# A mixture of experts whose routing weights reach the partitions by a read of DRAM instead of a matmul

## The diff under test

The spreading matmul, its bank and its 0/1 matrix are gone. The routing weights (one part, not split) are transposed, stored to a DRAM tensor `comb_rows`, and read back for each pair with each expert's row of 2048 values repeated over 64 partitions: 1 MB of SBUF per pair, into two buffers. GpSimd multiplies the SiLU's result with them. VectorE multiplies this with the up product. The split of the expert weights goes from GpSimd to ScalarE (high) and VectorE (low), with four raw buffers, all asked for at the start, and three slots of split weights. Gate and up have two banks each, the down product runs three steps behind the up product, the loops are unrolled, and the residual is added by VectorE at the end instead of by 16 matmuls.

```diff
-        hi_lo = m.sb("hi_lo", [P, TILES, 2, MOE_E], F32R)
+        combT = m.sb("combT", [P, TILES // 2, P])
...
-            k.link(tt(sel[:, :, :], sel[:, :, :], inverse[:, :].unsqueeze(2).broadcast_to(wide), ALU.mult))
-            k.link(nc.vector.tensor_copy(hi_lo[:, :, 0, :], sel[:, :, :]))
-            tt(hi_lo[:, :, 1, :], sel[:, :, :], hi_lo[:, :, 0, :].bitcast(F32), ALU.subtract).then_inc(comb_ready, 1)
+            tt(sel[:, :, :], sel[:, :, :], inverse[:, :].unsqueeze(2).broadcast_to(wide), ALU.mult).then_inc(comb_ready, 1)
...
+        LAG, RING, SLOTS, RAWS = 3, 4, 3, 4
+        g_bank, u_bank = ([m.bank(f"{n}{i}") for i in range(2)] for n in ("g", "u"))
+        comb = m.sb("comb", [P, 2, TOKENS])
...
+            def load_weights(unit):
+                if unit >= RAWS:
+                    sp.wait_ge(w_ready, unit - RAWS + 1)
+                source = io["pairs"][:, W * (unit - 1):W * unit] if unit else io["shared"]
+                sp.dma_start(raw[:, unit % RAWS, :], source).then_inc(raw_loaded[unit % RAWS], 16)
+
+            def load_comb(pair):
+                if pair >= 2:
+                    sp.wait_ge(scaled_ready, (pair - 1) * NG)
+                for a in range(2):
+                    row = comb_rows[2 * pair + a:2 * pair + a + 1, :, :].rearrange("e t p -> e (t p)")
+                    sp.dma_start(comb[MOE_F * a:MOE_F * a + MOE_F, pair % 2, :], row.broadcast_to([MOE_F, TOKENS])).then_inc(comb_loaded[pair % 2], 16)
+
+            for unit in range(RAWS):
+                load_weights(unit)
+            sp.wait_ge(comb_kept, 2)
+            for odd in range(2):
+                sp.dma_start(comb_rows[:, odd:TILES:2, :], combT[MOE_E * odd:MOE_E * odd + MOE_E, :, :]).then_inc(rows_stored, 16)
+            sp.wait_ge(rows_stored, 32)
+            load_comb(0)
+            load_comb(1)
+            for pair in range(2, PAIRS):
+                load_comb(pair)
+                if pair + 2 < UNITS:
+                    load_weights(pair + 2)
...
         @block.gpsimd
-                    nc.gpsimd.tensor_tensor(w_hi[:, slot, :], raw[:, slot, :], one[:, :].broadcast_to([P, W]), ALU.mult).then_inc(w_hi_ready, 1)
-                    pool.wait_ge(w_hi_ready, pair + 1)
-                    return nc.gpsimd.tensor_tensor(w_lo[:, slot, :], raw[:, slot, :], w_hi[:, slot, :].bitcast(F32), ALU.subtract)
+            for n in range(NG, N):
+                pair, g = n // NG - 1, n % NG
+                if g == 0:
+                    pool.wait_ge(comb_loaded[pair % 2], 32 * (pair // 2 + 1))
+                pool.wait_ge(silu_ready, n + 1)
+                if n >= NG + 2:
+                    pool.wait_ge(hid_ready, n - 1)
+                nc.gpsimd.tensor_tensor(scaled[:, n % 2, :], gate[:, n % 2, :], comb[:, pair % 2, 512 * g:512 * g + 512], ALU.mult).then_inc(scaled_ready, 1)
...
         @block.tensor
-                        nc.tensor.matmul(c_bank[:, :], spread[:, slot, :, :].rearrange("p a f -> p (a f)"),
-                                         combT[:, 512 * g:512 * g + 512], start=True, stop=True).then_inc(c_ready, 1)
...
-                        nc.tensor.matmul(y_bank[g][:, P * i:P * i + P], x[:, 4 * g + i, :], ident[:, :], start=False, stop=False)
...
+            def up(n):
+                unit, g = n // NG, n % NG
+                hi, lo = (t[:, 512 * g:512 * g + 512] for t in (tok_hi, tok_lo))
+                if g == 0:
+                    pe.wait_ge(w_ready, unit + 1)
+                if n >= 2:
+                    pe.wait_ge(silu_ready, n - 1)
+                split_product(g_bank[n % 2][:, :], (unit % SLOTS, slice(0, P)), hi, lo, True, True).then_inc(g_ready, 1)
+                if n >= 2:
+                    pe.wait_ge(hid_ready, n - 1)
+                split_product(u_bank[n % 2][:, :], (unit % SLOTS, slice(P, 2 * P)), hi, lo, True, True).then_inc(u_ready, 1)
...
+            for n in range(1, N + LAG):
+                if n < N:
+                    up(n)
+                if n >= LAG:
+                    down(n - LAG)
...
         @block.scalar
+            def round_weights(unit):
+                act.wait_ge(raw_loaded[unit % RAWS], 16 * (unit // RAWS + 1))
+                if unit >= SLOTS:
+                    act.wait_ge(hid_used, (unit - SLOTS + 1) * NG)
+                nc.scalar.activation(w_hi[:, unit % SLOTS, :], raw[:, unit % RAWS, :], ACT.Copy).then_inc(w_hi_ready, 1)
...
+            for n in range(1, N + 1):
+                if n < N:
+                    silu(n)
+                high(n - 1)
+                if n % NG == 1 and 2 <= n // NG + 1 < UNITS:
+                    round_weights(n // NG + 1)
...
         @block.vector
-                        nc.vector.tensor_tensor(hid[:, n % 2, :], gu[:, n % 2, :], c_bank[:, :], ALU.mult).then_inc(hid_ready, 1)
...
+                nc.vector.tensor_tensor(hid[:, n % RING, :], gated, u_bank[n % 2][:, :], ALU.mult).then_inc(hid_ready, 1)
...
+            for n in range(N + 1):
+                if n < N:
+                    hidden(n)
+                if n:
+                    low(n - 1)
+                if n % NG == 2 and 2 <= n // NG + 1 < UNITS:
+                    weights_rest(n // NG + 1)
...
+    comb_rows = nc.dram_tensor("comb_rows", (MOE_E, TILES, P), F32, kind="Internal").ap()
```

More of the change, by code:

```diff
@@ L298 @@
         ffn=dict(wgT=[P, INTER], wuT=[P, INTER], wdT=[P, INTER // P, D], downT=[P, EXPERTS], up=[P, E_CHUNKS, D]),
-        gating=dict(gate_w=[P, MOE_E], bias=[P, MOE_E], half_id=[P, MOE_E]))
+        gating=dict(gate_w=[P, MOE_E], bias=[P, MOE_E]))
     def __init__(self, m, io):
@@ L1039, in _, with expert_ffn @@
             statistics(TILES // T - 1, T - 1)
-def expert_ffn(nc, io, x, stats, xnT, ident, eps, out, early):
+def expert_ffn(nc, io, x, stats, xnT, ident, eps, out, early, comb_rows):
     with ExitStack() as keep:
-        mk = Memory(nc, keep, "f1")
-        combT = mk.sb("combT", [P, TOKENS], F32R)
-        gate_w, bias, half_id = (early.tensors["gating"][n] for n in ("gate_w", "bias", "half_id"))
+        gate_w, bias = (early.tensors["gating"][n] for n in ("gate_w", "bias"))
         m = Memory(nc, keep, "f1g")
@@ L1055, in expert_ffn @@
         total, inverse = m.sb("total", [P, TILES]), m.sb("inverse", [P, TILES])
[L1056 to L1088, removed]
+        chain, logits_ready, score_ready, comb_ready, comb_turned, comb_kept = (
+            m.sem(n) for n in ("chain", "logits_ready", "score_ready", "comb_ready", "comb_turned", "comb_kept"))
         def gate_vector(dve):
@@ L1394, in program @@
-def program(nc, io, out):
+            tt(sel[:, :, :], sel[:, :, :], inverse[:, :].unsqueeze(2).broadcast_to(wide), ALU.mult).then_inc(comb_ready, 1)
+        m = Memory(nc, keep, "f1e")
+        W = 3 * P
+        NG = TOKENS // 512
+        UNITS = 1 + PAIRS
+        N = UNITS * NG
+        LAG, RING, SLOTS, RAWS = 3, 4, 3, 4
+        g_bank, u_bank = ([m.bank(f"{n}{i}") for i in range(2)] for n in ("g", "u"))
+        y_bank = [m.bank(f"y{i}") for i in range(NG)]
+        norm = Norm(nc, m, x, xnT, ident, eps, stats, banks=[g_bank[0], u_bank[0]])
@@ new lines, in expert_ffn @@
+        logit_bank = comb_bank = [g_bank[1], u_bank[1]]
+        turn_bank = g_bank + u_bank
+        tok_hi, tok_lo = m.sb("tok_hi", [P, TOKENS], F32R), m.sb("tok_lo", [P, TOKENS], F32R)
+        raw = m.sb("raw", [P, RAWS, W])
+        w_hi, w_lo = m.sb("w_hi", [P, SLOTS, W], F32R), m.sb("w_lo", [P, SLOTS, W], F32R)
+        comb = m.sb("comb", [P, 2, TOKENS])
+        gate, scaled, hid = m.sb("gate", [P, 2, 512]), m.sb("scaled", [P, 2, 512]), m.sb("hid", [P, RING, 512])
+        hid_hi, hid_lo = m.sb("hid_hi", [P, RING, 512], F32R), m.sb("hid_lo", [P, RING, 512], F32R)
@@ new lines, in expert_ffn @@
+        yT = m.sb("yT", [P, TOKENS])
+        raw_loaded = [m.sem(f"raw{i}_loaded") for i in range(RAWS)]
+        comb_loaded = [m.sem(f"comb{i}_loaded") for i in range(2)]
+        rows_stored, tok_hi_ready, tok_lo_ready, w_hi_ready, w_ready = (
+            m.sem(n) for n in ("rows_stored", "tok_hi_ready", "tok_lo_ready", "w_hi_ready", "w_ready"))
+        g_ready, u_ready, silu_ready, scaled_ready, hid_ready, hi_ready, lo_ready, hid_used = (
+            m.sem(n) for n in ("g_ready", "u_ready", "silu_ready", "scaled_ready", "hid_ready", "hi_ready", "lo_ready", "hid_used"))
@@ new lines, in expert_ffn, with _ @@
+        y_kept, turned, x_ready, stored = (m.sem(n) for n in ("y_kept", "turned", "x_ready", "stored"))
+        block = keep.enter_context(nc.Block())
+        @block.sync
+        def _(sp):
+            def load_weights(unit):
[21 more added lines that the diff above has]
+                    load_weights(pair + 2)
+            for g in range(NG):
+                sp.wait_ge(x_ready, g + 1)
+                sp.dma_start(out[:, 4 * g:4 * g + 4, :], x[:, 4 * g:4 * g + 4, :]).then_inc(stored, 16)
+            sp.wait_ge(stored, 16 * NG)
@@ new lines, in _ @@
+        @block.gpsimd
+        def _(pool):
```

(119 more changed lines are left out.)

201 lines of the change are left out of this document (removed).

## The program it belongs to

```python
def _L1_ffn_ref(hidden_states, gate_w, gate_bias, We_gate, We_up, We_down, Ws_gate, Ws_up, Ws_down):
    # E = 64 experts, F = 64, K = 8
    x = hidden_states.reshape(-1, h)
    tidx, tw = _gate(x, gate_w, gate_bias)      # 8 of 64 experts per token, and their weights
    w_dense = jnp.zeros((T, E), tw.dtype).at[jnp.arange(T)[:, None], tidx].add(tw)

    def body(acc, ws):
        wg, wu, wdn, cw = ws
        hmid = jax.nn.silu(x @ wg) * (x @ wu)
        return (acc + cw[:, None] * (hmid @ wdn), None)
    y, _ = jax.lax.scan(body, jnp.zeros_like(x), (We_gate, We_up, We_down, w_dense.T))
    shared = jax.nn.silu(hidden_states @ Ws_gate) * (hidden_states @ Ws_up) @ Ws_down
    return y.reshape(b, s, h) + shared
```

## The kernel as it stood

| | before |
|---|---|
| time, median of 3 runs (us) | 1059.27 (1058.91 to 1060.19) |
| the profiled execution: time, span (us) | 1058.9, 1057.1 |
| the mixture of experts in it (us) | 690.4 to 1057.1 |
| its loop, 740 to 1040: TensorE busy | 59.34 of every 60 us, granted clock 1.00 |
| the same, VectorE busy | 48.8 to 50.5 of every 60 us |
| the same, ScalarE busy | 27.5 to 27.9 of every 60 us |
| the same, GpSimd busy | 14.4 to 16.0 of every 60 us |
| the same, traffic of the DMA engines | 13 to 23 GB/s |
| the first 1/40 of the span: traffic, DMA engines' busy share | 249 GB/s, 0.8 |
| VectorE's selection of the experts | 704.65 to 723.6 |
| its last two operations, the split of the weights | 0.69 and 1.23 |
| the first matmul of step 1 | 726.88 |

### Its profile

The page is one execution under the profiler, slowest core; times in us unless marked ns, Lnnn a source line. Parts: engine busy times, 40 slices in busy tenths (PEclk is TensorE's granted clock), DMA queues, the critical chain, the costliest instruction groups (busy, mean ns, idle before and its releaser), DMA issues. The chain is left out here.

```text
span 1057.1 us, 17348 instructions
## 1 busy us (share of the span) xinstructions
PE 940.5 (89%) x5400; PEld 783.1 (74%) x5400; DVE 850.0 (80%) x1802; ACT 697.0 (66%) x1956; POOL 191.2 (18%) x172
## 2 busy tenths in 40 slices
PE   7899987678989889898986799945999999999997
PEld 5577865568989889897986478834777777777776
DVE  5588751969989999999996688776788888888887
ACT  4788647989898898989880788542444444444444
POOL 0044300100011100110120144300212222222120
PEclk9999989888999999999999899977999999999999
DMA  8000000000000000000000000000000000000001
GB/s 249 1 1 2 1 21 1 1 1 1 2 2 0 0 0 1 0 0 1 1 2 1 0 2 1 1 23 8 21 17 22 22 15 22 22 15 22 22 15 40
DMA packets 10665, 15.29 MB, mean 14 GB/s; under 512 B 2032, under 2 KB 8816, under 8 KB 10224
## 3 DMA queue, kind: packets, MB, share of 16 engines
q1 hardware_dynamic: 10320, 13.95, 4.4%
q10 hardware_dynamic: 288, 0.68, 0.2%
HBM read 13.58 MB, written 1.05 MB: 14 GB/s over the span
## 5 line engine op out<-in xcount | busy, mean ns | idle before, releaser
L808 ACT ACTIVATE f0t_prod<-f0t_ex 128x128 f32<-128x128 f32 x896 | 264.2, 390 | 1.3 <-DVE f0t_kept L943 1.1
L721 PE MATMUL f0t_weight<-f0t_diag,f0t_kept 128*128 128x128 f32 x1408 | 180.3, 292 | 41.3 <-DVE f0t_carrier L959 39.5
L721 PEld LDWEIGHTS f0t_weight<-f0t_diag,f0t_kept 128*128 128x128 f32 x1408 | 176.6, 207 | 44.7 <-issue 23.8
L1305 ACT ACTIVATE f1e_gate<-f1e_g 128x512 f32<-128x512 f32 x132 | 79.1, 599 | 171.8 <-PE f1e_g L1226 171.8
L1350 DVE TENSOR_TENSOR f1e_gu<-f1e_gate,f1e_u 128x512 f32<-128x512 f32 x132 | 90.9, 688 | 49.9 <-PE f1e_u L1226 28.7
L925 DVE SCALAR_TENSOR_TENSOR f0t_kept<-f0t_prod,f0t_bar 128x1024 f32<-128x1024 f32 x88 | 117.0, 1329 | 0.6
L1361 DVE TENSOR_TENSOR f1e_hid_lo<-f1e_hid,f1e_hid_hi 128x512 fp32r<-128x512 f32 x132 | 97.9, 742 | 0.1
L1357 DVE TENSOR_TENSOR f1e_hid<-f1e_gu,f1e_c 128x512 f32<-128x512 f32 x128 | 88.0, 688 | 8.4
L1312 ACT ACTIVATE f1e_hid_hi<-f1e_hid 128x512 fp32r<-128x512 f32 x132 | 82.3, 624 | 1.1 <-DVE f1e_hid L1357 1.1
L842 POOL TENSOR_TENSOR f0t_diag<-main_ident,f0t_inverse 128x128 f32<-128x128 f32 x16 | 14.3, 891 | 376.3 <-DVE f0t_ratio L908 376.3
L1201 POOL TENSOR_TENSOR f1e_w_hi<-f1e_raw,f1e_one 128x384 fp32r<-128x384 f32 x33 | 27.3, 828 | 264.3 <-PE f1e_y L1226 261.9
(11 more groups left out here) (224 smaller groups left out, 2032.6 us busy)
## 6 DMA issues: line engine op xcount, KB each, us to landing
f1e_raw<-in_pairs SPq DMA_DIRECT2D x32, 192.0 KB, 2.3
main_x<-in_x SPq DMA_DIRECT2D x1, 1024.0 KB, 10.3
early_downT<-in_downT SPq DMA_DIRECT2D x1, 1024.0 KB, 8.7
early_up<-in_up SPq DMA_DIRECT2D x1, 1024.0 KB, 10.8
out_x<-main_x SPq DMA_DIRECT2D x4, 256.0 KB, 2.9
a0s_wk<-in_Wk SPq DMA_DIRECT2D x1, 512.0 KB, 4.2
a0s_wv<-in_Wv ACTq DMA_DIRECT2D x1, 512.0 KB, 5.2
a0s_wqT<-in_WqT SPq DMA_DIRECT2D x2, 256.0 KB, 6.9
```

The costliest lines, as they stand in the source:

```text
L721: last = nc.tensor.matmul(weight_bank[half][c // 4][:, P * (c % 4):P * (c % 4) + P], kept[:, half, s, P * c:P * c + P], diag[:, k % 2, s, ...
L808: last = nc.scalar.activation(prod[:, half, h, SUBKEYS * a:SUBKEYS * a + SUBKEYS], ex[:, k % 2, Y + SUBKEYS * h:Y + SUBKEYS * h + SUBKEYS] ...
L1305: nc.scalar.activation(gate[:, n % 2, :], g_bank[:, :], ACT.Silu).then_inc(silu_ready, 1)
```

## Timing with the edit

New time over old: 1.0085, so slower.

The kernel after takes 1068.28 us (1067.75 to 1069.41, 4 runs) where the kernel before takes 1059.28 us beside it: 1.0085 times as long, with a 95% interval of 1.0068 to 1.0103. It is 9 us slower, where 42 us less were forecast. The profiled execution took 1067.75 us, its span is 1065.9 us.

The account below looks back on a forecast made before the run. TensorE was taken to bound the kernel in the expert loop. Gains of 40 (matmuls) + 8 (head) - 4 (slips) - 2 (drain) = 42 us gave 1017 us, range 1003 to 1045 us.

Parts of the forecast that it names:

- The work removed: Expert loop on TensorE: nine matmuls instead of ten, 0.32 us less per step, 40 us over 126 steps.
- The hitches of before: Expert loop before the change: at each new pair TensorE waits for GpSimd's weight split, making steps 2.42 us, not 2.33.
- the end behind it: Drain at the kernel's end: forecast about 2 us longer.
- the longer chain is covered, I add 4 us for slips: Expert loop: two banks and a lag of three cover SiLU, GpSimd, hidden, high, low, some 6 us; 4 us lost.
- Three slots deep: Expert weights: the split moves to engines with room, three slots deep; no separate size given.
- The size of VectorE's work: Expert loop, per step: two operations of about 0.7 us plus a quarter split, some 1.6 us, fitting in 2.10 us.
- The rival: Routing-weight read, 1 MB per pair: 10.8 us against 8.4 available, kernel ending near 1086 us; chance of slower 0.14.
- The store through DRAM and the first read: Before the expert loop: store about 3 us, 1 MB read about 6 us, behind shared-expert steps TensorE can do meanwhile.
- The head: Before step 6: earlier selection, halved transposes, no residual matmuls, deeper pipeline; step 6 at 737 instead of 744.99, 8 us gained.

## Afterwards

### Why the prediction was wrong

**The main cause.** The kernel after took 1068.28 us against 1059.28 because TensorE's first matmul of a pair waits about 1.54 us for VectorE's split of that pair's weights into a high and a low part, in 31 of the 32 pairs, 48.0 us in all. The split stands in VectorE's order behind the hidden product of a unit's step 2 and the low part of step 1, and both come late: the hidden product waits for GpSimd's new multiplication, and the low part takes 1.5 instead of 0.7 us because it and that multiplication hold each other up. With the split moved one step earlier alone, the kernel took 1020.23 us instead of 1068.28, and the wait was gone. It takes the late place, the length of GpSimd's step and the hold-up together: with GpSimd's multiplication cut to 64 of 512 columns, the wait was gone in the late place too (1005.48 us).

**The work removed: right.** A tenth of the matmuls was to go, 0.32 us a step from 2.42 to 2.10. Undisturbed steps take 2.04 us, which over 126 steps is 7.6 us more gain than forecast, and with GpSimd's operation cut to 64 of 512 columns, so that nothing waits, the whole kernel takes 1005.48 us. The gain was there; in the kernel after it turned into a wait. A pair takes 10.21 us (884.58 to 894.79), of which 4 x 2.04 = 8.16 are TensorE's work and 2.05 the stall, the restart behind it and a short wait for a low part; before it took 9.7, 4 x 2.33 = 9.32 of work and 0.35 of hitches. So 1.2 us less work, 0.35 us of hitches gone and 2.05 us of new waiting make a pair 0.5 us longer. The hitches of before had been put down to TensorE's wait for GpSimd's split itself; the trace has 3.3 us of waiting for GpSimd's copy of the 0/1 matrix behind the split, and 10.3 us, in 35 weight loads, for VectorE's low part. From the first matmul of step 6 to the last matmul of the down product 325.6 us pass (734.25 to 1059.87) where 305.3 passed before (744.99 to 1050.28): 20.3 us more. The start came 10.7 us earlier and the end behind it is 0.8 us shorter (2 us longer had been forecast), which gives the 8.8 us between the spans.

**The step that failed: "the longer chain is covered, I add 4 us for slips".** The argument looked at the lag of three steps between up and down product, and there it holds: in the loop the weight loads that wait for the low part waited 0.3 us at the most. It never looked at the other product of VectorE's queue, the split weights. The weights of a unit are needed only two steps (4.1 us) after TensorE begins step 2 of the unit before, and the chain to that step's hidden product, one low part and the split is longer than this: 5.9 us in the trace (step 2 begins at 888.84, the split ends at 894.74). "Three slots deep" gave room in the buffers, but the place in VectorE's queue decides when the split is made, and that place was late. The term was 4 us and measured 64 (1068.28 with the stall; 1004.32 with the split earlier and GpSimd on 64 columns), 48 of them by the place of the split alone, with all the work kept.

**The size of VectorE's work: wrong.** Its step was summed as two operations of 0.7 us and a quarter of a split, 1.6 us, beside 1.79 us for GpSimd. GpSimd took 1.29 to 1.77 us, so that was safe; but the low part took 1.11 us in the mean, up to 1.69. It had already shown in the trace of before: there most low parts took 0.685 us and one beside GpSimd's split 0.96 us, and the mean of 0.741 us hid it. GpSimd's own 1343 ns, from which the 1.79 us were worked out, was held up in the same way: the one subtraction that met no low part took 0.99 us. With GpSimd's step kept at 1.31 us but spent on a fill that reads nothing, the low part took 0.685 us, the stall shrank to 0.40 us and the kernel took 1029.25 us. The Trainium skill, "SBUF — State Buffer", section "SBUF: two separate sides", says that VectorE and GpSimd share a pair of ports under an exclusive lock, held by the one that starts first for its whole instruction, and that a VectorE operation with two SBUF inputs takes part only against a GpSimd operation that reads SBUF. The trace agrees: the low part (two inputs in SBUF) goes from 0.68 to 1.5 us, the hidden product (one input in PSUM) stays at 0.68 us, and beside the fill VectorE does not wait.

**The rival: right to doubt it.** The fear was the read of 1 MB per pair, at 10.8 us against 8.4. It lands in about 7 us, after the first pair GpSimd never waits for it, and without the reads beyond the first two pairs the kernel took 1068.64 us, no change. The reason given against the rival did not add up as it stood: at 249 GB/s 1 MB takes 4.2 us, not 6, and some 2 us from issue to landing have to be added to get there. The slower outcome came by a way that the prediction had priced at 4 us. The store through DRAM and the first read were forecast as 3 and 6 us; the later half of the store took 3.7 us and that of the first read 6.5, and the whole trip 11.4 us (722.77 to 734.16).

**The head: right.** Step 6 was forecast to begin at 737 instead of 744.99; it began at 734.25 and waited 1.1 us inside, for the first read. The earlier start keeps the loss at 9 us instead of 20.

**What stays open.** With the split earlier, 16 us stand between 1020.23 us and the floor of 1004.32. VectorE sat idle for 1.2 of 220 us there, its low part took 1.5 us, and TensorE's weight load waited for it in each step, 24.1 us in all; in the kernel at the floor (the split earlier, and GpSimd on 64 of 512 columns) TensorE waits for nothing in the loop. So VectorE sets the pace, and the contention is the likely price. The kernel at the floor had both the contention and the length of GpSimd's step taken away; no run took the contention alone away in that order.

### What to carry to other kernels

When work moves to an engine "with room", write down its place in that engine's order and what stands in front of it: an engine idle a quarter of the time can still deliver late, and a one-line move in its order can decide what a change is worth (48 us here: with it the change gains 39 us, without it it loses 9). Work that is needed once per round and depends on nothing recent belongs ahead of the operations that wait for a long chain. And when GpSimd gets a steady stream of two-input operations, add them to VectorE's own two-input SBUF operations as if both ran on one engine. With the split earlier that sum, an estimate, is 4 x (0.68 + 1.29) + 0.55 = 8.4 us a pair, and 8.6 were measured. VectorE's operation with one of its two inputs in PSUM stayed free of it here (0.68 us).

### What the runs showed of the hardware that was not expected

VectorE's 128x512 subtraction of two SBUF tensors took 0.68 us alone or beside GpSimd's fill, and mostly 1.49 to 1.69 us when GpSimd's 128x512 multiplication had started first; when it started first itself, GpSimd took 1.75 instead of 1.29 us.

GpSimd's 128x512 multiplication from SBUF took 1.29 us undisturbed, 2.5 ns a column. The 1343 ns for 384 columns in the kernel before, 3.5 ns a column, were disturbed by VectorE's low part; at 693.72, with no low part beside it, the same subtraction took 0.99 us, 2.6 ns a column.

A row of 8 KB read from DRAM and repeated over 64 partitions, 512 KB, landed 6.4 us after its issue with a second one beside it, about 7 us for 1 MB. A traffic of 123 GB/s instead of 21 left the durations of the engines' operations as they were: 1111 and 1105 ns for the low part, 1395 and 1390 for GpSimd's multiplication, 680 both times for the hidden product.

Nine matmuls of 128x512 took 2.04 us, 0.227 us each, where ten took 2.33 us before, 0.233 each, both at a granted clock of 1.00. No run tells why.
